# Retention layers with a mixture of experts: causal products ahead of the masked state, and the masked state stored with the sub-chunk innermost

## The chip, the core and the metric

The kernel runs on one core of a Trainium2 chip. A core has a matrix engine (PE, which multiplies a stationary operand, its weights, with a moving one and writes to PSUM banks), a vector engine (DVE), a scalar engine (ACT), GpSimd (POOL), a queue of its own for transfers (SP), and SBUF, a memory of 128 partitions. Each engine works through its own list of instructions in order, and semaphores tie the lists together. The metric is the device time of one execution in microseconds, the median of several runs.

## The reference

Two parts are computed from the same normalised input and added to it: four retention layers (the part that this change touches) and a mixture of eight experts.

```python
Q = _rotate((x @ Wq), cos, sin); K = _rotate((x @ Wk), cos, -sin); V = x @ Wv   # 8 heads of 16
att = jnp.einsum('bnhd,bmhd->bhnm', Q, K) * Dm        # Dm[n,m] = gamma_h**(n-m), 0 for n < m
Y = jnp.einsum('bhnm,bmhd->bnhd', att, V)
Y = (Y - mu) * rsqrt(var + EPS)                        # over each head
Y = Y.reshape(B, S, D) * gn_s + gn_b
return swish(x @ Wg) * Y @ Wo
# a layer:
Yr = _retention(_layer_norm(X), ...) + X
X = gelu(_layer_norm(Yr) @ W1[i]) @ W2[i] + Yr
```

X is 2 sequences of 2048 tokens with 128 features, L = 4 layers. All of it is fp32.

## The kernel before

The 4096 tokens are 32 chunks of 128, taken four at a time: a group is 512 tokens, and there are 8 groups in each of 4 layers, so 32 groups in a row. The program is one long software pipeline written out by hand. Step t works on group t+1 (projections, rotation, transposes, sums for the state: flag sp_), on group t (attention: sa), on group t-1 (group norm and gate: sg), on group t-2 (output projection, second norm, first half of the feed-forward: sf) and on group t-3 (its second half: sh). The experts run once as a block between two steps. Nothing schedules the instructions: each engine's function `step` lists them in order, and the `wait_ge` calls tie them.

Retention is computed in sub-chunks of 64 tokens (SUBS = 8 in a group). Within a sub-chunk PE makes scores (`scores`, line 486) in four banks, named s0 to s3, one for each pair of heads r; DVE multiplies each bank with the causal triangle and writes `probs` (`causal_scores`, line 876, recorded at line 757 as all of DVE's `tt` are), and PE multiplies `probs` with the values (`values`, line 506). What comes from earlier sub-chunks goes through a state: DVE scans over the sub-chunks (line 911) into `state`, a tile of 32 columns v by 9 entries i, the sub-chunk i innermost. DVE then spreads it over four column blocks r and masks it with a block-diagonal constant into `smask` (line 931), and `earlier` (line 497) uses 32 columns of `smask` as PE's weights, 32 times in a step, once for each i and r. Each multiplication of fp32 appears in the trace as two weight loads (PEld) and two matmuls (PE), so 64 of each.

The banks order much of the rest. The four score banks are 2, 5, 6 and 7. Bank 2 goes next to p1, bank 5 to t2, bank 6 to p2 and bank 7 to p3, where p0 to p3 are the four projections for the queries and keys (`project`, line 478) and t2 is the transpose of the second norm's output `xhat2`. `free` makes PE wait until DVE has read the score bank (`probs_ready[r]`). PE's order in a step is: var, wo, w2, t1, scores, v, p0, p1, g, t2, p2, p3, earlier, values, w1, rt, tq, tk, sums. On DVE the masked state stands ahead of the four causal products, and both stand behind the scan, the two additions to the residual and the statistics of the second norm. ACT, in its own order, copies v (line 688), then makes `xhat2` (recorded at line 664), for which it needs POOL's scale `nmr` (line 994).

Of the kernel before, what the change touches and what calls it, by code (L numbers as in the profile page):

```python
# [14 lines left out]
P = 128  # L15
GC = 4
GT = GC * P
HP = P // 2
# [12 lines left out]
SUBS = 2 * GC  # L31
# [47 lines left out]
def retention_moe(nc, x, wqkv, wg, wo, w1, w2, ln, gn, gate, ew1, eb1, ew2, eb2,  # L79
                  consts, rope_c, rope_s, out):  # L80
    NTOK, D = x.shape
# [19 lines left out]
    with ExitStack() as ctx:  # L101
        def sb(name, shape, dt=F32):
            return ctx.enter_context(nc.sbuf_tensor(name, shape, dt))
# [13 lines left out]
        blockdec = cst[:, BLOCKDEC:BLOCKDEC + P]  # L117
# [34 lines left out]
        state = sb("state", [P, 32, SUBS + 1])  # L152
        nothing = sb("nothing", [P, 32])

        smask = sb("smask", [P, SUBS, D])
        ysb = sb("ysb", [P, 2, GT])
        ysq = sb("ysq", [P, GT])
        vare = sb("vare", [P, GC * H])
# [95 lines left out]
        def place(name):  # L254
            return bank[BANK_USES[PLACE[name]][1]]

        def y_bank(a):
            return bank[3 + a]
# [15 lines left out]
        def need(eng, s, value):  # L274

            if value > 0:
                eng.wait_ge(s, value)

        def stages(t):
            return tuple(0 <= t + k < STEPS for k in (1, 0, -1, -2, -3))  # L280
# [11 lines left out]
        def layer_of(i):  # L292
            return i // NG

        def group_of(i):
            return i % NG

        def row(ap, i):
            return ap[:, i:i + 1]

        def group_rows(ap, i):
            g = group_of(i)
            return ap[:, GC * g:GC * g + GC, :]
# [6 lines left out]
        def cols(j, n=P):  # L310
            return slice(n * j, n * j + n)

        def flat(ap):
            return ap.rearrange("p a b -> p (a b)")
# [69 lines left out]
        def _(pe):  # L384
# [112 lines left out]
            def earlier(par):  # L497

                for i in range(SUBS):
                    for r in range(4):  # L500
                        last = pe.matmul(y_bank(i % 2)[cols(r, 32), cols(i // 2, HP)], smask[:, i, cols(r, 32)],  # L501
                                         qT[:, par, 2, cols(i, HP)], start=i < 2, stop=False,
                                         tile_position=(0, 32 * r), skip_group_check=True)
                return last
# [33 lines left out]
            def step(t, par, n):  # L538
# [58 lines left out]
                if sa:  # L597
                    need(pe, y_ready, n(-1))
                    pe.wait_ge(smask_ready, n(0))
                    earlier(par).then_inc(inter_done, 1)  # L600
                    pe.wait_ge(probs_ready[1], n(0))
                    values(par, (0, 1))
                    pe.wait_ge(probs_ready[3], n(0))
                    values(par, (2, 3)).then_inc(av_done, 1)
# [142 lines left out]
        def _(dve):  # L747
# [8 lines left out]
            def tt(out, a, b, op):  # L756
                return nc.vector.tensor_tensor(out, a, b, op)  # L757
# [9 lines left out]
            for k in range(4):  # L767
                dve.wait_ge(d_x[k], 16)
                for c in range(8):
                    last = nc.vector.bn_stats(stats[:, c, :], xin[:, 8 * k + c, :])  # L770
                link(last)
                for c in range(8):
                    last = nc.vector.bn_aggr(mv0[:, 8 * k + c, :], stats[:, c, :])
# [34 lines left out]
            for l in range(L):  # L808
                last = tt(wv[:, l], wv[:, l], mean[:, l, :].unsqueeze(2).to_broadcast([P, H, DH]), ALU.add)
# [66 lines left out]
            def causal_scores(t, n, r):  # L876

                dve.wait_ge(scores_psum[r], n(0))
                need(dve, av_done, n(-1))
                tt(probs[:, r].rearrange("p (v n) -> p v n", n=HP), place(f"s{r}")[:, :].rearrange("p (v n) -> p v n", n=HP),  # L880
                   causal.unsqueeze(1).to_broadcast([P, SUBS, HP]), ALU.mult).then_inc(probs_ready[r], 1)
# [20 lines left out]
            def step(t, par, n):  # L902
                sp_, sa, sg, sf, sh = stages(t)
                if sg:
                    dve.wait_ge(var_psum, n(-1))
                    need(dve, rstd_ready, n(-2))
                    nc.vector.tensor_scalar(vare[:, :], place("var")[:, 0:GC * H], EPS, None,  # L907
                                            ALU.add).then_inc(vare_ready, 1)
                if sa:
                    dve.wait_ge(kv_read, n(0))  # L910
                    nc.vector.tensor_tensor_scan(flat(state), cst[:, CHAIN:CHAIN + 32 * (SUBS + 1)], flat(halfsums), 0.0,  # L911
                                                 ALU.mult, ALU.add).then_inc(scanned, 1)
                if sf:
                    dve.wait_ge(wo_psum, n(-2))
                    x = group_rows(res, t - 2)
                    tt(x, x, place("wo")[:, :].rearrange("p (j d) -> p j d", d=D), ALU.add).then_inc(attn_added, 1)
                    dve.wait_ge(attn_added, n(-2))
                    ln_stats(t - 2, ln2, n(-2))
                if sh:
                    x = group_rows(res, t - 3)  # L920
                    if t - 3 >= LAST_LAYER:
                        x = group_rows(xin, t - 3)
                        dve.wait_ge(merged, GC * (group_of(t - 3) + 1))
                        tt(x, x, group_rows(res, t - 3), ALU.add).then_inc(summed, 1)
                        dve.wait_ge(summed, t - 2 - LAST_LAYER)
                    dve.wait_ge(w2_psum, n(-3))
                    tt(x, x, place("w2")[:, :].rearrange("p (j d) -> p j d", d=D), ALU.add).then_inc(ffn_added, 1)
                if sa:
                    dve.wait_ge(scanned, n(0))
                    need(dve, inter_done, n(-1))  # L930
                    tt(smask[:].rearrange("p i (r v) -> p i r v", v=32),
                       state[:, :, 0:SUBS].rearrange("p v i -> p i v").unsqueeze(2).to_broadcast([P, SUBS, 4, 32]),
                       blockdec.rearrange("p (r v) -> p r v", v=32).unsqueeze(1).to_broadcast([P, SUBS, 4, 32]),
                       ALU.mult).then_inc(smask_ready, 1)
                    for r in range(4):
                        causal_scores(t, n, r)
                if sp_:
                    rotate(t, par, n, 0)
                    rotate(t, par, n, 1)
                    dve.wait_ge(tanh_ready, n(1))  # L940
                    nc.vector.scalar_tensor_tensor(out=row(gateT, (t + 1) % 4), in0=tanhT[:, :].unsqueeze(1), scalar=1.0,
                                                   in1=place("g")[:, :].unsqueeze(1), op0=ALU.add,
                                                   op1=ALU.mult).then_inc(gate_ready, 1)
                    rotate(t, par, n, 2)
                    rotate(t, par, n, 3)
                if t + 2 < STEPS:
                    ln_stats(t + 2, ln1, n(2))
                c = t - 1 - EXPERTS_AT
                if 0 <= c < NCH:
                    dve.wait_ge(d_gather[c % 2], 16 * (c // 2 + 1))  # L950
                    nc.vector.scalar_tensor_tensor(out=row(xin, c), in0=row(rows_now, c % 2), scalar=row(weight, c),
                                                   in1=row(xin, c), op0=ALU.mult, op1=ALU.add).then_inc(merged, 1)
                if sg:
                    dve.wait_ge(rt_psum, n(-1))
                    l = layer_of(t - 1)
                    y = ysb[:, 1 - par, :]
                    nc.vector.scalar_tensor_tensor(out=y, in0=place("rt")[:, :], scalar=row(gn_sb, l),  # L957
                                                   in1=y, op0=ALU.mult, op1=ALU.mult).then_inc(z1_ready, 1)
                    dve.wait_ge(z1_ready, n(-1))
                    need(dve, wo_psum, n(-2))  # L960
                    nc.vector.scalar_tensor_tensor(out=zT[:, :].unsqueeze(1), in0=y.unsqueeze(1),
                                                   scalar=row(gn_sb, l + L), in1=row(gateT, (t - 1) % 4), op0=ALU.add,
                                                   op1=ALU.mult).then_inc(zT_ready, 1)
                if sp_:
                    dve.wait_ge(q_ready, n(1))
                    nc.vector.tensor_scalar(qT[:, 1 - par, 1, :], qT[:, 1 - par, 2, :],
                                            cst[:, HEADMASK + 1:HEADMASK + 2], None, ALU.mult).then_inc(qb_ready, 1)

            run_steps(step, experts)


# [138 lines left out]
```

## Time and profile before

| | us |
|---|---|
| median of 3 runs (778.1 to 778.94) | 778.44 |
| the profiled execution | 781.64 |
| its span, first to last instruction | 779.9 |
| PE busy | 649.0 (83%) |
| weight loads busy | 503.4 (65%) |
| DVE busy | 524.7 (67%) |
| ACT busy | 390.4 (50%) |
| POOL busy | 480.3 (62%) |

The first 195 us or so hold the loads, the gate, the first steps and the experts; from there to about 740 us the steps follow one another, each some 17 to 18 us long. An engine's busy time counts overlapping instructions once. PE's loads and matmuls overlap, and the end of a matmul is modelled, so PE busy does not mean PE at its peak. In the rows, bank and buffer numbers are left out of the names.

### The profile page before, as it was taken

How to read it: one execution, taken by the hardware profiler on the slowest of the kernel's cores; microseconds unless marked ns; L12 is line 12 of the kernel's file. 1: busy time of each engine (PE TensorE's matmuls, PEld its weight loads, DVE VectorE, ACT ScalarE, POOL GpSimd, SP SyncE). 2: the span in 40 equal slices, each digit the busy share in tenths (PEclk: the TensorE clock that was granted, in tenths of full speed). 3: DMA queues.
4: the chain of work that ended last, by engine and by line, in shares of the span. 5: the costliest groups of instructions: out<-in, count | busy, mean ns of one | idle time of the engine just before them, and what ended most of it. 6: DMA issues, size and time to landing. Idle time of an engine off the chain costs nothing.

```text
span 779.9 us, 32573 instructions
## 1 busy us (share of the span) xinstructions
PE 649.0 (83%) x14028; PEld 503.4 (65%) x14028; DVE 524.7 (67%) x1524; ACT 390.4 (50%) x884; POOL 480.3 (62%) x436
## 2 busy tenths in 40 slices
PE   2746099999799898998998999989989988988755
PEld 1335067777577777777776777777767767767633
DVE  6655012123878788788888887878868878888532
ACT  1522122332465565665565656666555656555431
POOL 4137600111877777777787777777767877777540
PEclk9967589999999999999999999999999999999886
DMA  8911123431000000000000000000000000000000
GB/s 269 368 44 53 50 69 110 129 112 35 6 7 7 8 6 10 7 6 7 8 6 7 7 7 7 8 10 6 7 6 7 7 6 20 21 19 21 23 18 27
DMA packets 26558, 30.23 MB, mean 39 GB/s; under 512 B 2984, under 2 KB 21424, under 8 KB 25904
## 3 DMA queue, kind: packets, MB, share of 16 engines
q1 hardware_dynamic: 23056, 21.32, 8.7%
q0 software_dynamic: 3072, 6.82, 2.8%
q8 instruction: 111, 1.82, 1.0%
q14 instruction: 31, 0.25, 0.1%
q10 hardware_dynamic: 288, 0.01, 0.0%
HBM read 18.70 MB, written 9.45 MB: 36 GB/s over the span
## 4 chain that ended last, share of the span: by engine, by line
PE 35%; DVE 18%; issue 11%; ACT 9%; POOL 2%; DVEq 0%; DMA 0%; ACTq 0%; POOLq 0%
PE bank L391 18%; PE bank L512 8%; PE bank L386 5%; DVE res L757 4%; PE bank L501 4%; DVE stats L788 4%; DVE state L911 3%; DVE probs L757 2%; ACT qT L728 2%; ACT halfsums L737 2%; ACT qT L727 2%; DVE mv L793 2%; DVE smask L757 1%; ACT halfsums L735 1%; POOL rs L981 1%
## 5 line engine op out<-in xcount | busy, mean ns | idle before, releaser
L981 POOL TENSOR_TENSOR rstd<-vare,power 128x16 f32<-128x16 f32 x64 | 186.6, 2915 | 46.1 <-DVE vare L907 44.1
L391 PE MATMUL bank<-wqkv_all,xT 128*128 128x256 f32 (+1 forms) x512 | 108.7, 348 | 33.1 <-DVE probs L757 26.7
L664 ACT ACTIVATE xhat<-res,nmr,rs 128x128 f32<-128x128 f32 x256 | 105.4, 492 | 37.4 <-POOL nmr L994 34.1
L981 POOL TENSOR_TENSOR rs<-ve,power 128x4 f32<-128x4 f32 (+1 forms) x68 | 76.0, 1118 | 68.1 <-DVE ve L797 55.8
L391 PEld LDWEIGHTS bank<-wqkv_all,xT 128*128 128x128 f32 x512 | 72.2, 197 | 55.6 <-DVE probs L757 39.5
L1042 POOL TENSOR_TENSOR qk<-rc,rs_ 128x256 f32<-128x256 f32 x120 | 85.3, 732 | 21.8 <-DVE rs_ L757 21.8
L757 DVE TENSOR_TENSOR probs<-bank,cst 128x512 f32<-128x512 f32 x128 | 79.2, 681 | 1.9 <-PE bank L492 1.9
L512 PE MATMUL bank<-probs,vpad 64*32 64x64 f32 x4096 | 66.5, 221 | 15.8 <-issue 15.7
L957 DVE SCALAR_TENSOR_TENSOR ysb<-bank,gn_sb,ysb 128x512 f32<-128x512 f32 x32 | 24.0, 751 | 75.7 <-PE bank L386 75.7
L512 PEld LDWEIGHTS bank<-probs,vpad 64*32 64x32 f32 x4096 | 58.3, 108 | 21.9 <-issue 18.9
L715 ACT COPY ysb<-bank 128x256 f32<-128x256 f32 x64 | 24.1, 376 | 96.1 <-PE bank L512 96.1
L391 PE MATMUL bank<-x2T,w_all 128*128 128x512 f32 x128 | 68.0, 656 | 1.9 <-ACT x2T L701 1.9
L391 PE MATMUL bank<-w_all,hT 128*128 128x128 f32 x512 | 64.2, 280 | 0.8 <-ACT hT L723 0.8
L757 DVE TENSOR_TENSOR smask<-state,cst 128x1024 f32<-128x1024 f32 x32 | 64.0, 2001 | 0.1
L391 PEld LDWEIGHTS bank<-w_all,hT 128*128 128x128 f32 x512 | 61.4, 196 | 2.3 <-issue 2.3
L1026 POOL DMA_DIRECT2D slot_y<-e_room x8 | 7.2, 898 | 86.7 <-DVE e_room L757 86.7
L386 PE MATMUL bank<-cst,xhat 128*128 128x128 f32 x256 | 40.6, 283 | 20.7 <-ACT xhat L664 20.7
L788 DVE BATCH_NORM_STATS2 stats<-res 128x6 f32<-128x128 f32 x256 | 55.4, 278 | 1.1
L386 PEld LDWEIGHTS bank<-cst,xhat 128*128 128x128 f32 x256 | 31.6, 145 | 37.4 <-issue 26.2
L757 DVE TENSOR_TENSOR rc<-bank,ropec 128x256 f32<-128x256 f32 x128 | 53.0, 414 | 3.1 <-POOL qk L1042 3.0
L652 ACT ACTIVATE e_hT<-bank,b_sb 128x512 f32<-128x512 f32 x32 | 22.0, 687 | 65.7 <-PE bank L391 62.7
L757 DVE TENSOR_TENSOR rs_<-bank,ropes 128x256 f32<-128x256 f32 x128 | 52.8, 412 | 0.0
(105 smaller groups left out, 1304.2 us busy)
## 6 DMA issues: line engine op xcount, KB each, us to landing
e_room<-in_ew SPq DMA_DIRECT2D x16, 256.0 KB, 3.2
slot_x<-e_hT SPq DMA_DIRECT2D x8, 320.5 KB, 15.5
e_room<-slot_x SPq DMA_DIRECT2D x8, 320.0 KB
slot_y<-e_room POOLq DMA_DIRECT2D x8, 320.0 KB, 4.3
xin<-in_x SPq DMA_DIRECT2D x4, 512.0 KB, 7.9
ropec<-in_rope_c SPq DMA_DIRECT2D x2, 1024.0 KB, 7.9
ropes<-in_rope_s SPq DMA_DIRECT2D x2, 1024.0 KB, 10.3
out<-xin SPq DMA_DIRECT2D x8, 256.0 KB, 2.3
```

Source lines behind the costliest of these rows:

```text
L386: mm = pe.transpose(dst, src, ident[0:src.shape[0], 0:src.shape[0]])
L391: return pe.matmul(dst, lhsT, rhs, start=start, stop=stop)
L501: last = pe.matmul(y_bank(i % 2)[cols(r, 32), cols(i // 2, HP)], smask[:, i, cols(r, 32)], qT[:, par, 2, cols(i, HP)], start=i < 2, stop=F ...
L512: last = pe.matmul(y_bank(a)[cols(r, 32), cols(j, HP)], vpad[halves[a], par, j, cols(2 * r + m, 32)], probs[halves[a], r, cols(2 * j + m, ...
L664: last = act.activation(row(dst, j), row(x, j), ACT.Identity, bias=nmr[:, j:j + 1], scale=rs[:, j:j + 1])
L715: act.copy(ysb[:, par].rearrange("p (j n) -> p j n", n=HP)[:, dst, :], src)
L757: return nc.vector.tensor_tensor(out, a, b, op)
L788: last = nc.vector.bn_stats(st[:, j, :], x[:, j, :])
L911: nc.vector.tensor_tensor_scan(flat(state), cst[:, CHAIN:CHAIN + 32 * (SUBS + 1)], flat(halfsums), 0.0, ALU.mult, ALU.add).then_inc(scanne ...
L957: nc.vector.scalar_tensor_tensor(out=y, in0=place("rt")[:, :], scalar=row(gn_sb, l), in1=y, op0=ALU.mult, op1=ALU.mult).then_inc(z1_ready, 1)
L981: return nc.gpsimd.tensor_tensor(out, v, power[:, 0:v.shape[1]], ALU.pow)
L1042: nc.gpsimd.tensor_tensor(qk[:, j, :], rc[:, j % 2, :], rs_[:, j % 2, :], ALU.add).then_inc(qk_ready[j], 1)
```

## The change

On DVE the four causal products of a step move ahead of the masked state. `smask` gets another layout: before, sub-chunk i outermost and 128 contiguous columns in each; now block r, column v, and the sub-chunk i innermost. DVE's write stays contiguous, its read of `state` runs along i, and the block-diagonal constant is repeated eight times along i. PE's weights for one (i, r) are now 32 columns that lie 8 elements (32 bytes) apart.

```diff
-        smask = sb("smask", [P, SUBS, D])
+        smask = sb("smask", [P, 4, 32, SUBS])
...
-                        last = pe.matmul(y_bank(i % 2)[cols(r, 32), cols(i // 2, HP)], smask[:, i, cols(r, 32)],
+                        last = pe.matmul(y_bank(i % 2)[cols(r, 32), cols(i // 2, HP)], smask[:, r, :, i],
...
                 if sa:
+                    for r in range(4):
+                        causal_scores(t, n, r)
                     dve.wait_ge(scanned, n(0))
                     need(dve, inter_done, n(-1))
-                    tt(smask[:].rearrange("p i (r v) -> p i r v", v=32),
-                       state[:, :, 0:SUBS].rearrange("p v i -> p i v").unsqueeze(2).to_broadcast([P, SUBS, 4, 32]),
-                       blockdec.rearrange("p (r v) -> p r v", v=32).unsqueeze(1).to_broadcast([P, SUBS, 4, 32]),
+                    tt(smask[:], state[:, :, 0:SUBS].unsqueeze(1).to_broadcast([P, 4, 32, SUBS]),
+                       blockdec.rearrange("p (r v) -> p r v", v=32).unsqueeze(3).to_broadcast([P, 4, 32, SUBS]),
                        ALU.mult).then_inc(smask_ready, 1)
-                    for r in range(4):
-                        causal_scores(t, n, r)
```

DVE's list in a step before, from the second addition to the residual (res, from bank 1) to the first rotation (rc and rs_, from bank 0, where p0 stands):

```order
L757 TENSOR_TENSOR res<-res,bank1 128x512 [waits w2_psum]
L757 TENSOR_TENSOR smask<-state,cst 128x1024 [waits inter_done,scanned]
L757 TENSOR_TENSOR probs<-bank2,cst 128x512 [waits av_done,scores_psum0]
L757 TENSOR_TENSOR probs<-bank5,cst 128x512 [waits av_done,scores_psum1]
L757 TENSOR_TENSOR probs<-bank6,cst 128x512 [waits av_done,scores_psum2]
L757 TENSOR_TENSOR probs<-bank7,cst 128x512 [waits av_done,scores_psum3]
L757 TENSOR_TENSOR rc<-bank0,ropec 128x256 [waits qk_ready2,qkv_psum0]
L757 TENSOR_TENSOR rs_<-bank0,ropes 128x256
```

The same place now:

```order
L757 TENSOR_TENSOR res<-res,bank1 128x512 [waits w2_psum]
L757 TENSOR_TENSOR probs<-bank2,cst 128x512 [waits av_done,scores_psum0]
L757 TENSOR_TENSOR probs<-bank5,cst 128x512 [waits av_done,scores_psum1]
L757 TENSOR_TENSOR probs<-bank6,cst 128x512 [waits av_done,scores_psum2]
L757 TENSOR_TENSOR probs<-bank7,cst 128x512 [waits av_done,scores_psum3]
L757 TENSOR_TENSOR smask<-state,cst 128x1024 [waits inter_done,scanned]
L757 TENSOR_TENSOR rc<-bank0,ropec 128x256 [waits qk_ready2,qkv_psum0]
L757 TENSOR_TENSOR rs_<-bank0,ropes 128x256
```

The one instruction on `smask` has moved behind four others; nothing else on DVE has. PE's list is the same before and now. This is the piece of it that waits for DVE: v and p0, p1 (behind `probs_ready0`), g, t2, p2, p3, then `earlier` and `values`.

```order
L391 MATMUL bank<-wqkv_all,xT 128x128 [waits xT_ready,ffn_added]
L391 MATMUL bank<-wqkv_all,xT 128x128 x3
L391 MATMUL bank<-wqkv_all,xT 128x256 [waits xT_ready]
L391 MATMUL bank<-wqkv_all,xT 128x256 [waits probs_ready0]
L391 MATMUL bank<-xT,wg_all 128x512 [waits v_ready]
L386 MATMUL bank<-cst,xhat 128x128 [waits x2hat_ready,probs_ready1]
L386 MATMUL bank<-cst,xhat 128x128 x3
L391 MATMUL bank<-wqkv_all,xT 128x256 [waits probs_ready2]
L391 MATMUL bank<-wqkv_all,xT 128x256 [waits probs_ready3]
L501 MATMUL bank<-qT,smask 32x64 [waits smask_ready,y_ready]
L501 MATMUL bank<-qT,smask 32x64 x31
L512 MATMUL bank<-probs,vpad 32x64 [waits probs_ready1]
```

No instruction is added or taken away on any engine; only the weights' stride at line 501 differs on PE.

## Rows read from the trace of the kernel before

**Rows 1.** The page: busy time, share of the span, instructions of each engine.
```profile
PE 649.0 (83%) x14028; PEld 503.4 (65%) x14028; DVE 524.7 (67%) x1524; ACT 390.4 (50%) x884; POOL 480.3 (62%) x436
```

**Rows 2.** Waits of the whole span: who for whom, total us, times, longest.
```profile
PEld bank L391 <- DVE probs L757: 39.5, 32, 1.3
PE bank L391 <- DVE probs L757: 26.7, 30, 0.9
```

**Rows 3.** Timeline, PE, one step: start, us, what, xcount [idle before <-releaser].
```profile
600.09 1.95 PE L391 MATMUL bank<-w_all,hT 128*128 128x128 f32 x16
...
602.41 1.21 PE L492 MATMUL bank<-qT,kT 32*64 32x128 f32 x64
603.67 1.59 PE L391 MATMUL bank<-wqkv_all,xT 128*128 128x128 f32 x10
606.20 0.70 PE L391 MATMUL bank<-wqkv_all,xT 128*128 128x256 f32 x2 [0.93 <-DVE probs L757]
606.73 1.02 PE L391 MATMUL bank<-xT,wg_all 128*128 128x512 f32 x2
607.59 0.60 PE L386 MATMUL bank<-cst,xhat 128*128 128x128 f32 x4
...
608.99 1.10 PE L501 MATMUL bank<-qT,smask 128*32 128x64 f32 x64
```

**Rows 4.** Timeline, DVE, the same step.
```profile
602.94 0.68 DVE L757 TENSOR_TENSOR res<-res,bank 128x512 f32<-128x512 f32 x1
603.54 2.00 DVE L757 TENSOR_TENSOR smask<-state,cst 128x1024 f32<-128x1024 f32 x1
605.45 2.48 DVE L757 TENSOR_TENSOR probs<-bank,cst 128x512 f32<-128x512 f32 x4
607.84 0.42 DVE L757 TENSOR_TENSOR rc<-bank,ropec 128x256 f32<-128x256 f32 x1
```

**Rows 5.** Timeline, ACT, the same step.
```profile
598.77 0.59 ACT L731 COPY kT<-bank 128x512 f32<-128x512 f32 x1
599.24 0.27 ACT L735 COPY halfsums<-nothing 128x32 f32<-128x32 f32 x1
...
604.87 0.58 ACT L688 COPY vpad<-bank 128x512 f32<-128x512 f32 x1 [1.57 <-PE bank L391]
605.59 1.65 ACT L664 ACTIVATE xhat<-res,nmr,rs 128x128 f32<-128x128 f32 x4
```

**Rows 6.** Timeline, POOL, the same step.
```profile
604.20 1.36 POOL L994 TENSOR_TENSOR nmr<-nmu,rs 128x4 f32<-128x4 f32 x1
```

**Rows 7.** Timeline, POOL and DVE, an earlier step (208 to 216 us).
```profile
212.18 0.20 POOL L994 TENSOR_TENSOR nmr<-nmu,rs 128x4 f32<-128x4 f32 x1
```
```profile
211.20 2.46 DVE L757 TENSOR_TENSOR probs<-bank,cst 128x512 f32<-128x512 f32 x4
```

**Rows 8.** Groups by form, DVE, whole span: busy us, mean ns, idle before.
```profile
L757 DVE TENSOR_TENSOR probs<-bank,cst 128x512 f32<-128x512 f32 x128 | 79.2, 681 | 1.9 <-PE bank L492 1.9
L757 DVE TENSOR_TENSOR smask<-state,cst 128x1024 f32<-128x1024 f32 x32 | 64.0, 2001 | 0.1
L757 DVE TENSOR_TENSOR rc<-bank,ropec 128x256 f32<-128x256 f32 x128 | 53.0, 414 | 3.1 <-POOL qk L1042 3.0
L757 DVE TENSOR_TENSOR e_room<-bank,g_max 128x256 f32<-128x256 f32 x2 | 0.8, 419 | 0.0
L757 DVE TENSOR_TENSOR e_room<-cst,g_rev 128x256 f32<-128x256 f32 x1 | 0.6, 597 | 0.0
```

**Rows 9.** Timeline, weight loads (PEld), the same step as rows 3.
```profile
598.04 0.65 PEld L522 LDWEIGHTS bank<-vpad,qk 64*32 64x32 f32 x64 [0.17 <-issue]
598.73 0.35 PEld L545 LDWEIGHTS bank<-cst,ysq 128*32 128x32 f32 x32
...
608.98 0.94 PEld L501 LDWEIGHTS bank<-qT,smask 128*32 128x32 f32 x64 [0.33 <-issue]
```

**Rows 10.** Line 501, weight loads: duration of one in ns, min/median/max.
```profile
L501 PEld LDWEIGHTS bank<-qT,smask x2048: 105/110/178, 66.5 to 736.9; 128*32 128x32 f32 x187
```

## The prediction, made before the changed kernel ran

> **What bounds the kernel now.** I read the page's busy line first: PE is busy 83% of the span and nothing else comes near, DVE being second with 67% [rows 1]. A share alone doesn't tell what a step waits for, so next came the list of waits. In it PE's matmuls of line 391 stand idle 26.7 us in 30 waits because of DVE's `probs`; the loads in front of them count 39.5 us for the same waits, since they may run ahead, and it is the matmuls that count [rows 2].  Then one step in the timeline. PE ends v and p0 at about 605.27, stands still for 0.93 us, and starts p1 at 606.20, right after the first of four causal products [rows 3]. These begin at 605.45, because DVE writes `smask` from 603.54 on for 2.00 us [rows 4]. The scores were there when PE's line 492 ended, at 602.41 + 1.21 = 603.62. From p1 on PE has no gap up to line 501 [rows 3]. So PE bounds the step, and DVE holds it up in one place, by 0.93 us.
>
> **The move.** Put the causal products first. DVE is through with the residual at 602.94 + 0.68 = 603.62 and the scores end at the same time, so the first product begins at about 603.66. In the row four of them take 607.84 - 605.45 = 2.39 us from start to start, 0.60 each. `probs_ready0` comes at about 604.35, and p1 can follow p0 at 605.27. The banks of t2, p2 and p3 become free at 604.9, 605.5 and 606.1, all ahead of PE. That wait goes: at most -26.7 us [rows 2].
>
> What is late next? PE's g would end 0.93 us sooner and t2 could start at 607.59 - 0.93 = 606.66. But t2 needs `xhat2` from ACT. ACT copies v from 604.87 and makes `xhat2` from 605.59 for 1.65 us [rows 5]. The start at 605.59 is POOL's doing: `nmr`, which took 0.20 us beside causal products [rows 7], took 1.36 us here and ended at 605.56, within 0.02 of the end of `smask` at 605.54 [rows 4, 6]. So POOL was held until DVE's `smask` was over. With `smask` moved away `nmr` ends at about 604.4, and ACT's own copy decides. ACT starts the next instruction about 0.47 us after the start of one of this size (598.77 to 599.24), so `xhat2` starts at 604.87 + 0.47 = 605.34 and ends at 606.99 [rows 5]. With 0.04 us for the hand-over t2 starts at 607.03. A new wait of 607.03 - 606.66 = 0.37 us appears at t2. In 30 steps: +11.1 us.
>
> In bounds: nothing if ACT is faster than I read it, and 0.93 us (the whole gain) if `xhat2` were to end at 607.55. ACT's copy is released by PE's v, whose start does not move (it waits for PE and for DVE's addition, both ahead of the change). I take 0.37.
>
> **smask behind the products.** It starts at 603.66 + 2.39 = 606.05. For its length: DVE needs 681 ns for 512 elements and 414 for 256, so 1.04 ns an element and some 150 fixed; `smask` takes 2001, (2001 - 150) / 1024 = 1.81 ns an element [rows 8]. What differs is that it reads `state` 36 bytes apart. The one that writes 32 elements apart (e_room<-cst,g_rev) shows a like cost, 597 against 414 ns, while an operand repeated innermost (g_max) costs nothing, 419 [rows 8]. After the change `state` is read in runs of eight, so 150 + 1024 x 1.04 = 1.22 us; the other end is 2.00 if runs don't help. It is done at 607.27, at worst 608.05. `earlier` would ask for it at 608.99 - 0.56 = 608.43 [rows 3]. So it costs PE nothing either way: v, p0, p1, g, t2, p2 and p3 hide it, with 1.16 us to spare, or 0.38. If that cover went, each 0.1 us would cost 3.2 us in 32 steps. Behind it on DVE stand the rotations, which began at 607.84 and now begin at 607.2 (at worst 608.0); p2's bank is read in the third of them, and their results are asked for by tq only behind the values, w1 and rt. The gate is asked for at w1. No engine asks for either sooner than it comes. DVE's 0.78 us less of work in a step is therefore worth nothing by itself, and neither is POOL's earlier start, except as told above.
>
> **The weights' stride.** Nothing in this trace loads weights with gaps, so this is bounded. The loads of line 501 follow each other at (0.94 - 0.11) / 63 = 13.2 ns [rows 9, 10]. Loads of 32 columns can go faster: at line 522, whose moving part is only 32 columns, (0.65 - 0.11) / 63 = 8.6 ns, and at line 545 7.7 ns [rows 9]. A moving column costs (1.95 - 0.28) / 15 / 128 = 0.87 ns by line 391's 16 of 128 [rows 3]; 64 of them are 56 ns, and four column blocks beside each other make that 14 ns. So line 501 is paced by its moving data now, and its loads have slack.
>
> Below: no cost, and no gain either, since the moving data paces it. Above: every column at DVE's 1.81 ns, one load after another, 57.9 ns each: (57.9 - 13.2) x 64 = 2.86 us a step, 91.5 us in 32 steps. Between ends so far apart I take the nearest row, a load of 32 columns at 8.6 ns, stretched by DVE's ratio 1.81 / 1.04 = 1.74: 15.0 ns. That is 1.8 ns over 13.2, 0.115 us a step, 3.7 us in 32 steps.
>
> The Trainium skill speaks against the change here. Advanced Engine Details and Errata, section "SBUF Cachelines", says that a line is 16 bytes, that full rate needs at least two accesses in the same line, and that a new line at every access pays. Columns 32 bytes apart cross at every one. DVE's 1.81 against 1.04 ns agrees with it; no run here shows it for weights. If it held for every column as it does on DVE, it would be the second rival below.
>
> **The sum.** -26.7 + 11.1 + 3.7 = -11.9 us. The profiled execution took 781.64, 3.2 above the median; from it 769.7, and from the median 778.44 - 11.9 = 766.5.
>
> **Rivals.**
> 1. The loads go at one column per access at PE's moving pace: 32 x 0.87 = 27.8 ns, 14.6 over 13.2, 0.93 us a step, 29.9 us in all: 778.44 - 15.6 + 29.9 = 792.7. For it: 8.6 ns for 32 columns is several columns per read, which a stride must break. Against: different column blocks may load beside each other, and then 56 ns of moving data hide 27.8 ns.
> 2. The loads pay DVE's penalty on top, one after another: 32 x (1.81 - 1.04) = 24.6 ns more each, 1.57 us a step, 50.4 us: 813.2. Slower than before wins as soon as the penalty of a load passes 15.6 / 32 / 64 = 7.6 ns. It shows as line 501 growing from 1.10 to some 2.7 us. By the extreme bound above it would be 854.
> 3. ACT isn't late at t2, so the whole wait is gained, and the loads cost nothing: 751.7. Against it stands the arithmetic of rows 5.
> 4. POOL's `nmr` is now held by four causal products in a row until 606.05, `xhat2` starts at 606.15 and ends at 607.80, t2 starts at 607.84: 0.25 us later than before, 7.5 us in 30 steps, with the loads' 3.7 us 789.6. Against it: 0.20 us beside products [rows 7].
> 5. The change does less than it says: PE's p1 is released but line 501 eats just that: 778.
>
> **Chances.** The forecast's own mechanism (p1 free, t2 waits a little, loads nearly hidden, 760 to 771) 0.47; rival 1 0.14, rival 2 0.16 with the extreme bound 0.04 more; rival 3 0.09; rival 4 0.03; rival 5 and what lies around it 0.07. Faster by over 0.2% (1.6 us, about what a measurement can tell from no change): 0.57; within it 0.06; slower 0.37. Cases of both signs hold much of the chance, so the range is wide: 755 to 812. The likeliest case by itself is 760 to 771.
>
> **What would show it.** PE's wait for `probs` before p1 falls from 26.7 us to almost nothing, and a wait of about 0.37 us for ACT's `xhat` appears at t2 instead. `nmr` of the second norm takes 0.2 us. `smask` takes about 1.22 us and no wait for it stands at line 501. Line 501's 64 matmuls still take 1.1 to 1.25 us; if that row shows 2 us or more the forecast is wrong, and the stride is why. If the row is unchanged and the time is too, then something in the chain through ACT or DVE sets the step which I took to be slack.

## The result, and the profile after

The changed kernel takes 764.75 us (764.3 to 765.88 in 4 runs) against 778.34 us before (778.1 to 778.94): 0.9826 of the time, 95% interval 0.9809 to 0.9844, or 13.6 us less. Forecast were 766.5 us. The profiled execution took 764.50 us with a span of 762.7. Since the profiled execution of before was 3.2 us above its median, the two profiles differ by 17 us, and sums over them come out a little too large.

The waits of PE in the profile after, as in [rows 2] (who for whom, total us, times, longest):

```profile
PE bank L386 <- ACT xhat L664: 33.1, 35, 4.2
...
PE bank L512 <- issue: 11.3, 13, 1.6
...
PE bank L501 <- DVE smask L757: 0.8, 1, 0.8
```

`probs` is no longer in the list; it stood there with 26.7 us. ACT's `xhat`, which was 20.7 us in 7 waits before, has become 33.1 in 35: one for nearly every step. `smask` is waited for once. The second line will matter later: the same line of before reads

```profile
PE bank L512 <- issue: 15.7, 16, 1.8
```

One step of PE in the timeline after (start, us, what, count [idle before <- releaser]), the counterpart of [rows 3]:

```profile
589.44 1.21 PE L492 MATMUL bank<-qT,kT 32*64 32x128 f32 x64
590.71 2.02 PE L391 MATMUL bank<-wqkv_all,xT 128*128 128x128 f32 x12
592.57 1.10 PE L391 MATMUL bank<-xT,wg_all 128*128 128x512 f32 x2
594.18 0.63 PE L386 MATMUL bank<-cst,xhat 128*128 128x128 f32 x4 [0.51 <-ACT xhat L664]
594.64 1.03 PE L391 MATMUL bank<-wqkv_all,xT 128*128 128x256 f32 x4
595.60 1.28 PE L501 MATMUL bank<-qT,smask 128*32 128x64 f32 x64
596.81 1.89 PE L512 MATMUL bank<-probs,vpad 64*32 64x64 f32 x128
```

and DVE, ACT and POOL in that step, the counterparts of [rows 4], [rows 5] and [rows 6]:

```profile
590.63 2.48 DVE L757 TENSOR_TENSOR probs<-bank,cst 128x512 f32<-128x512 f32 x4
593.03 1.21 DVE L757 TENSOR_TENSOR smask<-state,cst 128x1024 f32<-128x1024 f32 x1
...
591.91 0.59 ACT L688 COPY vpad<-bank 128x512 f32<-128x512 f32 x1 [1.59 <-PE bank L391]
592.39 1.65 ACT L664 ACTIVATE xhat<-res,nmr,rs 128x128 f32<-128x128 f32 x4
...
591.23 0.20 POOL L993 TENSOR_TENSOR nmr<-nmu,rs 128x4 f32<-128x4 f32 x1
```

v, p0 and p1 now follow each other without a gap (one row of 12). POOL's `nmr` is down from 1.36 to 0.20 us, ACT's `xhat2` starts 0.48 us after its copy of v, and PE stands 0.51 us at t2. From the start of v to the start of t2 it is 594.18 - 590.71 = 3.47 us; before it was 607.59 - 603.67 = 3.92 [rows 3]. That is 0.45 us a step.

Line 501, weight loads and matmuls after (shortest/middle/longest duration in ns), and its group over the whole span:

```profile
L501 PEld LDWEIGHTS bank<-qT,smask x2048: 136/152/178, 65.7 to 720.4; 128*32 128x32 f32 x187
L501 PE MATMUL bank<-qT,smask 128*32 128x64 f32 x2048 | 41.6, 234 | 0.8 <-DVE smask L757 0.8
```

Before, a load took 110 ns [rows 10] and the group's busy time was

```profile
L501 PE MATMUL bank<-qT,smask 128*32 128x64 f32 x2048 | 36.1, 224 | 0.0
```

so the stride costs 5.5 us in 32 steps; from the start of line 501 to that of line 512 it is 1.21 us after and 1.02 before. The two together, 30 x 0.45 - 5.5 = 8.0 us, leave 5.6 of the 13.6 us unexplained. The stalls of line 512 fell by 4.4 us besides, from 15.7 to 11.3; where they come from is the subject of experiments 5 to 7.

### The profile page after: what moved, and what is told of

Read it like the earlier page. It is cut to its first block, busy times and chain, and to the rows that moved or that the text cites. A ratio compares the mean times of both kernels' runs of the same rounds, so it can differ in the third digit from the quotient of the medians.

```text
span 762.7 us, 32573 instructions
## 1 busy us (share of the span) xinstructions
PE 650.2 (85%) x14028; PEld 504.8 (66%) x14028; DVE 499.9 (66%) x1524; ACT 387.8 (51%) x884; POOL 443.7 (58%) x436
## 3 DMA queue, kind: packets, MB, share of 16 engines
q8 instruction: 111, 1.82, 1.1%
## 4 chain that ended last, share of the span: by engine, by line
PE 37%; DVE 14%; ACT 14%; issue 8%; POOL 1%; ACTq 0%; DVEq 0%; DMA 0%; POOLq 0%
PE bank L391 17%; PE bank L512 8%; ACT xhat L664 7%; PE bank L386 6%; PE bank L501 5%; DVE res L757 4%; DVE stats L788 3%; DVE state L911 3%; ACT qT L728 2%; ACT halfsums L737 2%; ACT qT L727 2%; DVE mv L793 2%; ACT halfsums L735 1%; DVE xin L757 1%; POOL rs L980 1%
## 5 line engine op out<-in xcount | busy, mean ns | idle before, releaser
L391 PE MATMUL bank<-wqkv_all,xT 128*128 128x256 f32 (+1 forms) x512 | 100.5, 341 | 7.5 <-DVE xin L757 3.3
L391 PEld LDWEIGHTS bank<-wqkv_all,xT 128*128 128x128 f32 x512 | 74.7, 197 | 19.8 <-DVE res L757 9.0
L512 PE MATMUL bank<-probs,vpad 64*32 64x64 f32 x4096 | 65.2, 219 | 11.5 <-issue 11.3
L386 PE MATMUL bank<-cst,xhat 128*128 128x128 f32 x256 | 41.3, 286 | 33.1 <-ACT xhat L664 33.1
L386 PEld LDWEIGHTS bank<-cst,xhat 128*128 128x128 f32 x256 | 29.4, 145 | 57.4 <-issue 54.3
L1008 POOL DMA_INDIRECT slot_x<-res,slots x32 | 31.9, 997 | 30.8 <-DVE slots L846 20.9
```

The lines of the kernel that those rows point to most:

```text
L386: mm = pe.transpose(dst, src, ident[0:src.shape[0], 0:src.shape[0]])
L391: return pe.matmul(dst, lhsT, rhs, start=start, stop=stop)
L512: last = pe.matmul(y_bank(a)[cols(r, 32), cols(j, HP)], vpad[halves[a], par, j, cols(2 * r + m, 32)], probs[halves[a], r, cols(2 * j + m, ...
L1008: nc.gpsimd.indirect_dma_start(out=slot_x, out_offset=bass.IndirectOffsetOnAxis(ap=slots[:, c:c + 1], axis=0), in_=res[:, c, :], in_offset ...
```

## The experiments

All kernels of one batch ran on one chip together with the kernel before, which took 777.5 (experiments 1 to 4), 776.6 (5 to 8) and 776.9 us (9 and 10) in the three batches. The changed kernel's 764.75 us come from a batch of their own, in which the kernel before took 778.34. So a difference of an experiment from 764.75 us is uncertain by 1 to 2 us more than its range says, and where that matters the difference of the ratios is given beside it.

**1. The order alone.** `smask` keeps its old layout and PE its contiguous weights; only the causal products move ahead.

```diff
                 if sa:
+                    for r in range(4):
+                        causal_scores(t, n, r)
                     dve.wait_ge(scanned, n(0))
...
-                    for r in range(4):
-                        causal_scores(t, n, r)
```

> The causal products stand ahead of the masked state, but smask keeps its old layout, so its length stays 2.00 us and PE's weights are contiguous. Theory (PE bounds the step, the move alone removes the wait, the strided loads cost 0.17 us a step at line 501): smask would end some 0.8 us later than in the changed kernel, just about when PE asks for it, line 501 is back at 36.1 us in all instead of 41.6, and the time is the changed kernel's less 5.5 us: 759, or up to 762 if PE waits 0.1 us a step for smask. Rival (the shorter masked state is what gains): the time stays near 778, since PE then waits for smask what it waited for probs.

Measured: 770.28 us (768.44 to 771.37), ratio 0.9908 (0.9885 to 0.9932). The rival falls: the order alone gains 7 us. But my 759 to 762 falls as well, by 8 us or more, although line 501 is back at 36.1 us and PE waits for `smask` only 2.3 us in all. The step looks as in the changed kernel up to line 512. What differs is there:

```profile
PE bank L512 <- issue: 20.3, 18, 1.8
...
PE bank L501 <- DVE smask L757: 2.3, 2, 1.6
```

"issue" is idle time in which PE waits for nothing that the profile shows, here in the middle of the values' matmuls.

**2. The layout alone.** The masked state keeps its place ahead of the causal products, with the new layout and the strided weights.

```diff
                     need(dve, inter_done, n(-1))
-                    tt(smask[:].rearrange("p i (r v) -> p i r v", v=32),
+                    tt(smask[:], state[:, :, 0:SUBS].unsqueeze(1).to_broadcast([P, 4, 32, SUBS]),
...
                     for r in range(4):
                         causal_scores(t, n, r)
```

> The new layout (smask 1.21 us, weights 8 elements apart), but the masked state still ahead of the causal products. Theory: the first product comes 0.79 us earlier than before, p1 waits 0.93 - 0.79 = 0.14 us, and t2 waits for ACT as in the changed kernel, whose 0.5 us at t2 swallow the 0.14 us. So the time is the changed kernel's within 1 us: 765, and the move of the products is worth nothing once smask is short. Rival (the move is what gains): 778.4 + 5.5 = 784, the loads' cost without a gain.

Measured: 763.65 us (762.84 to 765.3), ratio 0.9829 (0.9807 to 0.9851). That is the changed kernel's time within what can be told. The wait for `xhat` at line 386 is 23.3 us in 34 waits here, shorter than the 33.1 of the changed kernel, since PE reaches t2 later by what it lost at p1; t2 itself starts at the same moment, 3.47 us after v (593.74 - 590.27). So in the presence of a short `smask` the move of the products is worth nothing. Either part alone frees PE, and both stop at ACT.

**3. The stride alone.** As the changed kernel, but PE reads 32 neighbouring elements of `smask`, which are not the values the computation needs.

```diff
-                        last = pe.matmul(..., smask[:, r, :, i],
+                        last = pe.matmul(..., smask[:].rearrange("p r v i -> p (r v i)")[:, P * i + 32 * r:P * i + 32 * r + 32],
```

> The changed kernel with PE reading 32 neighbouring elements of smask as weights, so other values than the reference's; everything else is the same. Measures the stride alone. Theory: line 501 falls from 41.6 us in all to 36.1, loads from 152 ns to 110, and the time by 5 to 6 us: 759. Rival (the loads are hidden, the rise of the rows is bookkeeping): 764.7.

Measured: 759.83 us (759.04 to 761.46), ratio 0.9784 (0.9762 to 0.9805): 4.9 us under the changed kernel, 3.3 by the ratios, and 3.8 under the layout-alone kernel of the same batch, which loads its weights 8 apart too. The loads are at 110 ns and the group at 36.1 us again, 5.5 us less, while the stalls of line 512 are 1.6 us longer (12.9 against 11.3). So the stride's price is on the path, and it is 3 to 5 us of time.

**4. t2 behind p3.** The changed kernel, with the transposes t2 moved on PE behind the last two projections.

```diff
-                if sf:
-                    free("t2", t)
-                    pe.wait_ge(x2hat_ready, n(-2))
-                    transposes("t2", lambda j: xhat2[:, j, :], t2_psum)
                 if sp_:
                     project(t, 2)
                     project(t, 3)
+                if sf:
+                    free("t2", t)
+                    pe.wait_ge(x2hat_ready, n(-2))
+                    transposes("t2", lambda j: xhat2[:, j, :], t2_psum)
```

> The changed kernel with the transposes t2 moved on PE behind p2 and p3. Theory (the new wait at t2 for ACT's xhat2, 0.51 us a step, sits on the path): p2 and p3 fill it, the wait goes, and the time falls by some 30 x 0.45 = 13 us, to 751. Rival (ACT's x2T, DVE or POOL holds the step as soon as that wait is gone): under 4 us gained, and a new wait shows, at w1 for x2T or at line 501 for smask.

Measured: 749.01 us (748.33 to 749.94), ratio 0.9642 (0.9624 to 0.966); once more in the last batch, 749.99 (748.62 to 751.2). The new wait was on the path:

```profile
PE bank L386 <- ACT xhat L664: 18.5, 6, 4.2
PE bank L512 <- issue: 17.4, 19, 1.4
```

33.1 us in 35 waits have become 18.5 in 6. It gives back more than the rows of the wait say: from v to line 501 the step takes 598.89 - 594.71 = 4.18 us, against 595.60 - 590.71 = 4.89 after. That is 0.71 us in a step where 0.51 us of idleness stood. But line 512's stalls are up from 11.3 to 17.4 us.

**What are these stalls?** Two kernels with the same PE step, the order-only kernel and the one with contiguous weights, give the answer. What PE does is the same in both; `smask` takes 2.00 us in the first and 1.22 in the second. The first takes 10.4 us longer (770.28 against 759.83), of which 7.4 are stalls in line 512 (20.3 against 12.9) and 1.8 the wait for `smask` (2.3 against 0.5). The step below is the same one in both. PE and DVE with the long `smask` (order only):

```profile
370.04 1.10 PE L501 MATMUL bank<-qT,smask 128*32 128x64 f32 x64
371.07 0.98 PE L512 MATMUL bank<-probs,vpad 64*32 64x64 f32 x55
373.15 1.13 PE L512 MATMUL bank<-probs,vpad 64*32 64x64 f32 x73 [1.10 <-issue]
...
367.44 2.02 DVE L757 TENSOR_TENSOR smask<-state,cst 128x1024 f32<-128x1024 f32 x1
```

and with the short one (contiguous weights):

```profile
367.74 1.10 PE L501 MATMUL bank<-qT,smask 128*32 128x64 f32 x64
368.77 2.13 PE L512 MATMUL bank<-probs,vpad 64*32 64x64 f32 x128
...
365.14 1.22 DVE L757 TENSOR_TENSOR smask<-state,cst 128x1024 f32<-128x1024 f32 x1
```

The long one is done at 369.46, 0.58 us ahead of line 501; the short one at 366.36, 1.38 us ahead. No wait shows in either, but the first stands still for 1.10 us after 55 matmuls, and in the second all 128 run through. The transfers of both, in a window that begins 2.00 us ahead of line 501 and is cut in 40 slices of 0.1 us (the first, 368.04 to 372.04):

```profile
DMA  0000000000000000000000007000000000000000
...
q8 instruction: 1, 0.02, 2.0%
```

and the second (365.74 to 369.74):

```profile
DMA  0000000000000000500000000000000000000000
...
q8 instruction: 1, 0.02, 1.5%
```

The only packet in either window is one of queue q8, kind "instruction". It comes in slice 25 with the long `smask` and in slice 17 with the short one, so 0.8 us later; `smask` too is 0.8 us later against line 501. In both it comes 1.0 us after `smask` is ready. The page tells what q8 is:

```profile
q8 instruction: 111, 1.82, 1.0%
```

111 packets with 1.82 MB, 16 KB each, and PE has 28,056 instructions (matmuls and loads), 253 for each; no other engine has a tenth as many. So I take q8 for the queue that fetches PE's program in blocks. Lines 501 and 512 are 384 instructions that pass in 3 us, the longest stretch of short instructions in the step, and where a block ends inside them PE can need the next one sooner than it comes. The stalls stand at the same places of the program in every kernel: 63, 38 or 35 matmuls ahead of the end of line 512 in the first steps after the experts, for instance

```profile
200.36 1.09 PE L512 MATMUL bank<-probs,vpad 64*32 64x64 f32 x63 [1.08 <-issue]
```

before, and after

```profile
199.20 1.09 PE L512 MATMUL bank<-probs,vpad 64*32 64x64 f32 x63 [1.62 <-issue]
```

So the idea (theory B below; what the sequencer does is not in the trace) is that the fetch is asked for only when PE's sequencer, which runs ahead of the matmuls, has passed a certain instruction, and that it can't pass one whose semaphore is still missing. A result that comes just before PE needs it then costs nothing at its own wait, and up to a microsecond behind it. Two experiments set this against the simpler theory A, that a wait with cover is free.

**5. Order alone, with t2 late.** Experiments 1 and 4 together, so that `smask` of 2.00 us is ready just as PE asks.

> Causal products ahead, smask in its old layout (2.00 us, contiguous weights), and t2 behind p3 on PE. Theory A (a wait that ends before PE needs it costs nothing): as the changed kernel with t2 late, 749, less 5.5 us for contiguous loads, plus at most 0.1 us a step of waiting for smask: 744 to 748. Theory B (PE's next block of instructions is fetched only when its sequencer has passed a wait, so a late smask also lengthens the stalls of about 1 us inside line 512 that no semaphore explains; they were 11.3 us in all in the changed kernel, 20.3 with the long smask behind the products, 17.4 with t2 late): smask is ready just as PE asks, the stalls sum to 20 us or more, and the time is 750 or above.

Measured: 762.22 us (760.22 to 764.21), ratio 0.9818 (0.9763 to 0.9874):

```profile
PE bank L512 <- issue: 23.0, 18, 1.6
...
PE bank L501 <- DVE smask L757: 7.7, 30, 1.1
```

Theory A expected 744 to 748. PE waits 7.7 us for `smask`, more than I allowed, but even with those, A would be at 752. The stalls are the longest of all kernels so far, 23.0 us, as B has it. They are 5.6 us over those of experiment 4, about half of the 10 us between A and the measured time; the other half isn't taken apart.

**6. smask one place later.** The changed kernel, with the masked state behind the first rotation on DVE.

```diff
                     for r in range(4):
                         causal_scores(t, n, r)
+                if sp_:
+                    rotate(t, par, n, 0)
+                if sa:
                     dve.wait_ge(scanned, n(0))
...
                 if sp_:
-                    rotate(t, par, n, 0)
                     rotate(t, par, n, 1)
```

> The changed kernel with the masked state one place later on DVE, behind the first rotation: it ends 0.67 us later and still 0.6 to 0.7 us before PE starts line 501. Theory A (cover is cover): nothing changes, 764.7. Theory B (the sequencer stands at line 501's wait and can't run on to where the next block of instructions is asked for): line 501 starts on time, yet the stalls inside line 512 grow from 11.3 us to some 16 to 20, and the time to 769 to 773.

Measured: 769.2 us (767.09 to 771.13 in 8 runs), ratio 0.9909 (0.9882 to 0.9936), 4.5 us over the changed kernel, 6.4 by the ratios:

```profile
PE bank L512 <- issue: 16.6, 18, 1.4
...
PE bank L501 <- DVE smask L757: 1.2, 3, 0.7
```

`smask` still ends 0.7 us ahead of line 501 in a step (560.46 + 1.21 = 561.67 against 562.39), and PE waits for it 1.2 us in the whole span. A falls; the stalls grew by 5.3 us and the time by about as much.

**7. t2 between lines 501 and 512.** As experiment 4, but t2 stands behind `earlier` and ahead of `values`.

> The changed kernel with t2 behind line 501 and ahead of line 512's values, so that four transposes of 0.44 us in all stand inside the longest run of short instructions. The wait at t2 is gone as with t2 behind p3. Theory B: the fetch gets 0.44 us more in each step that stalls, so the stalls shrink from 17.4 us to some 10, less what the earlier start of line 501 takes back, and the time is 743 to 747. Theory A (the stalls don't depend on what stands between): 749.

Measured: 750.54 us (749.96 to 751.27), ratio 0.9667 (0.9617 to 0.9717). A miss in the time: B expected 743 to 747, and A, with 749, came closer. But the stalls did shrink, which A doesn't have:

```profile
PE bank L501 <- DVE smask L758: 4.9, 1, 4.9
...
PE bank L512 <- issue: 12.9, 19, 1.4
```

from 17.4 us to 12.9, as B wants it. One wait of 4.9 us for `smask` that was a wait for `xhat` of about that size elsewhere is no loss (`xhat` stands at 14.6 us instead of 18.5). Where the 4.5 us went that the stalls gave back can be read from one step. Here

```profile
583.36 1.27 PE L501 MATMUL bank<-qT,smask 128*32 128x64 f32 x64
584.55 0.66 PE L386 MATMUL bank<-cst,xhat 128*128 128x128 f32 x4
585.14 1.89 PE L512 MATMUL bank<-probs,vpad 64*32 64x64 f32 x128
```

v starts at 579.60. From v to line 512 it is 5.54 us, and in experiment 4's step 5.38 (line 512 at 600.09, v at 594.71). So t2 takes 0.16 us more between lines 501 and 512 than ahead of them, some 4.8 us in 30 steps, which is what the stalls gave back. Why it takes more there is not shown.

**8 and 9. Weights 2 and 4 elements apart.** As experiment 3, with a step of 2 or 4 in the slice of `smask`, again with other values than the computation's.

```diff
+                        ... smask[:].rearrange("p r v i -> p (r v i)")[:, 256 * r + i:256 * r + i + 63:2],
+                        ... smask[:].rearrange("p r v i -> p (r v i)")[:, 256 * r + i:256 * r + i + 125:4],
```

> The changed kernel with PE reading as weights 32 elements of smask that lie 2 apart (8 bytes) and not 8 apart, so other values than the reference's. If what costs is that each column lies in another 16-byte line, two elements still share a line here and the loads take 110 ns, the time is that of contiguous weights, 759.8. If any gap costs, they take 152 ns and the time is 764.7.

> As with weights 2 elements apart, but 4 apart (16 bytes), so that every column lies in another 16-byte line; other values than the reference's. If what costs is a new line at every column, the loads take 152 ns and line 501 41 us in all, as 8 apart, and the time is 764.7. If it is only gaps over 16 bytes, 110 ns and 36 us, and 760.

Measured: 762.64 us (758.78 to 763.97) and 762.39 us (761.51 to 764.21). The scatter is too wide for 3 to 5 us to be told in the time, and the rows decide. Two apart:

```profile
L501 PEld LDWEIGHTS bank<-qT,smask x2048: 107/110/178, 64.0 to 715.6; 128*32 128x32 f32 x187
```

Four apart:

```profile
L501 PEld LDWEIGHTS bank<-qT,smask x2048: 134/149/178, 66.2 to 719.4; 128*32 128x32 f32 x187
```

With contiguous weights it is 110, with 8 apart 152. So columns 8 bytes apart load as fast as contiguous ones, and 16 bytes apart cost nearly as much as 32. This is what Advanced Engine Details and Errata of the Trainium skill, section "SBUF Cachelines", says: lines of 16 bytes, and two accesses in a line for full rate.

**10. A layout in pairs, with t2 late.** DVE makes `smask` in four instructions of two sub-chunks each, so that PE's columns lie 2 apart.

```diff
...
+                    for g in range(4):
+                        last = tt(smask[:, g, :].rearrange("p (r v b) -> p r v b", v=32, b=2),
+                                  state[:, :, 2 * g:2 * g + 2].unsqueeze(1).to_broadcast([P, 4, 32, 2]),
+                                  blockdec.rearrange("p (r v) -> p r v", v=32).unsqueeze(3).to_broadcast([P, 4, 32, 2]),
+                                  ALU.mult)
...
```

> A version that should beat the changed kernel with t2 late: smask is stored in four parts of two sub-chunks each, the sub-chunk of the pair innermost, so that PE's weights lie 2 elements apart; DVE makes it in four instructions of 256 elements, which read state in runs of two. Theory: line 501 falls to 36.1 us (-5 us); the four instructions take 1.3 us from start to start if runs of two read at full rate, 0.2 us longer than the one, which costs up to 2 us in stalls at line 512. Sum: 746 against the t2-late kernel's 749. Rival: runs of two that begin on an odd word are slow, smask takes 1.8 us or more, PE waits for it and the stalls grow to 23 us as with the long smask: 757 or more.

> The changed kernel with t2 behind p3 once more, on the same chip as the version with pairs, to compare the two: 749 again.

Measured: 752.03 us (748.63 to 752.87), ratio 0.9665 (0.9641 to 0.9689), beside 749.99 us (748.62 to 751.2), ratio 0.965 (0.9629 to 0.9671). It was forecast to win by 3 us and doesn't; the two can't be told apart. The stalls here and of experiment 4's kernel in this batch:

```profile
PE bank L512 <- issue: 23.7, 19, 1.6
```
```profile
PE bank L512 <- issue: 17.7, 18, 1.5
```

Line 501 did fall to 36.1 us, and the four instructions take 1.50 us (436 ns each). They end 0.41 us ahead of line 501 instead of 0.63, and its matmuls pass faster. The 5 us won there came back as 6.0 us of stalls, which is theory B once more, and more than the 2 us I had set down.

The kernels side by side. "Ahead" is how long before the start of line 501 in one step the last result was ready that PE needs up to there (`smask`, or the fourth causal product where `smask` is made first):

| kernel | weights | ahead, us | stalls in line 512, us (times) | time, us |
|---|---|---|---|---|
| before | contiguous | 1.06 | 15.7 (16) | 778.3 |
| changed | 8 apart | 1.36 | 11.3 (13) | 764.75 |
| layout alone | 8 apart | 1.41 | 9.8 (12) | 763.65 |
| contiguous weights | contiguous | 1.38 | 12.9 (14) | 759.8 |
| smask later | 8 apart | 0.72 | 16.6 (18) | 769.2 |
| order alone | contiguous | 0.57 | 20.3 (18) | 770.3 |
| changed, t2 late | 8 apart | 0.63 | 17.4 (19) | 749.0 |
| pairs, t2 late | 2 apart | 0.41 | 23.7 (19) | 752.0 |
| order alone, t2 late | contiguous | 0.15, PE waits for it | 23.0 (18) | 762.2 |
| changed, t2 between lines 501 and 512 | 8 apart | 0.22 | 12.9 (19) | 750.5 |

The less ahead, the longer the stalls, from 1.4 us down to 0.4; and at about the same distance they are shorter with the slow loads. The last row has t2 in the way and stands apart.

The traces also show that only about half of the stalls depend on `smask`. The first two steps after the experts aside, they are of two kinds, by where in line 512 PE stops.

- After 52 to 76 matmuls, in eight steps. There the packet starts some 1.1 us after the last missing result (`smask` or the fourth causal product) in every kernel (medians of 1.10 to 1.17 us). These stalls sum to 7.9 us in the order-only kernel and to 1.5 with contiguous weights.
- After 90 to 118 matmuls, in nine steps. There the packet starts 1.2 to 1.5 us (medians) after the start of line 501, whatever `smask` does, and the two kernels stall alike, 10.6 and 10.1 us. For instance, order only and contiguous weights:

```profile
251.38 0.76 PE L512 MATMUL bank<-probs,vpad 64*32 64x64 f32 x38 [0.96 <-issue]
```
```profile
249.79 0.76 PE L512 MATMUL bank<-probs,vpad 64*32 64x64 f32 x38 [0.93 <-issue]
```

In both kinds PE goes on 2.3 to 2.7 us (medians) after the packet's start. An early `smask` removes the first kind only. t2 between lines 501 and 512 cut the second, from 9.7 us in experiment 4 to 4.7 in experiment 7.

## Why the prediction was right, point by point

**The wait for `probs` goes: right.** 26.7 us before, none after. Read by starts it was more than its idle time: g starts 3.06 us after v before and 1.86 after, 1.20 and not 0.93 us sooner. So the pause cost 0.27 us more than its row says, as in experiment 4 (0.71 us for 0.51); why is not shown.

**A new wait of 0.37 us at t2, because of ACT: right in place and cause, too small.** The row says 0.51. `xhat2` ended at v + 3.33 us, as worked out (v + 3.32), since POOL's `nmr` was released as told. The term that was mis-sized is the hand-over from ACT to PE: 0.14 us (594.04 to 594.18), not 0.04. So the gain up to t2 is 0.45 us a step and not 0.56. Experiment 4 shows that this wait cost some 15 us. I had priced it and gone on; the better reading of the same rows was that t2 stood ahead of two projections which were ready to run.

**`smask` takes 1.22 us: right.** 1.214. Runs of eight read at 1.04 ns an element, though every other run begins on an odd word.

**`smask` behind the products costs nothing, with 1.16 us to spare or 0.38: wrong for the second.** In the changed kernel it was ready 1.36 us ahead and did no harm. But the sentence that it would cost nothing at its old length either, with 0.38 us to spare, fails: experiment 1 is that case, and stalls of 20.3 us against 12.9 are its price; experiment 6 shows it too, at 0.72 us to spare. The sum has no term for these stalls, though they stood in the waits of before with 15.7 us; they were put at nothing without a reason.

**The strided loads: 3.7 us forecast, 5.5 measured.** DVE's ratio on the load of 8.6 ns gave 15.0 ns a load; from the row of the changed kernel,

```profile
595.60 1.14 PEld L501 LDWEIGHTS bank<-qT,smask 128*32 128x32 f32 x64 [0.33 <-issue]
```

(1.14 - 0.15) / 63 = 15.7 ns. Rivals 1 and 2, 27.8 and 37.8 ns, fall. Experiment 3 puts the price in the time, 3 to 5 us. Rival 3 falls with ACT's wait, rival 4 with `nmr` at 0.20 us, and rival 5, of a stride that eats the gain, with the result.

**The sum.** Forecast -26.7 + 11.1 + 3.7 = -11.9 us, measured -13.6. By the rows it is -13.5 (0.45 in 30 steps), +5.5 for the loads, -4.4 for the stalls, together -12.4, and 1.8 us that PE waited less for the experts' first rows in this profile (25.2 against 27.0 us), which is not the change's doing. So it was partly luck that the time came out within 2 us of the forecast: two terms that I had sized 4 us too well were made good by one that I had not counted.

**What the change is made of.** I told it as a move that frees PE, with the layout as its price. Experiment 2 shows that the layout alone does as much as both, 763.65 us: a `smask` of 1.22 us frees PE in either place (ahead of the products it delays g by 0.4 us, which only shortens the wait for ACT). The order alone gives half (770.28), since its late `smask` brings the stalls back.

## What to carry to other kernels

When a wait is taken away, ask at once which instruction stalls next and whether one behind it could run in its place: here one group of transposes moved on PE was worth some 15 us, more than the whole change. A result that comes just in time was not free here, ahead of a long stretch of short instructions: ready 1.4 us ahead it left 1.5 us or less of the stalls that depend on it, ready 0.6 us ahead 5 to 8 us. Look for idle time marked "issue" at fixed places of the program. And price a wait by the distance between starts, not by the idle time in its row.

## What the runs showed of the hardware

- The queue q8 brings 16 KB packets, one for some 253 of PE's instructions. In eight steps the packet started some 1.1 us after the last missing result ahead of line 501, with the long and the short `smask` alike (in the step shown 1.0 us); PE stood 7.9 us in these steps in the one case and 1.5 in the other. In nine other steps it started 1.2 to 1.5 us after line 501 did, and PE stood 10.6 and 10.1 us.
- A weight load of 32 fp32 columns takes 110 ns contiguous or 2 elements apart, 149 ns 4 apart, 152 ns 8 apart. In the stream of line 501, where loads and matmuls of 64 moving columns overlap, the 42 ns more of a load 8 apart became 15.7 ns from load to load instead of 13.2.
- DVE reads fp32 36 bytes apart at 1.81 ns an element and in runs of eight at 1.04. In four instructions with runs of two it took 436 ns for 256 elements, against 414 for one that reads PSUM and contiguous data.
- POOL's small `nmr` took 1.36 us while DVE worked on the 2.00 us `smask` with both inputs in SBUF, and 0.20 us beside the causal products, whose one input is in PSUM. With `smask` of 1.22 us still ahead of the products it took 419 ns on average over all its 64 uses, with `smask` behind them 202 ns.
